# A linear-attention and expert kernel: the last stage's first products put between the last expert pairs, and its first rows loaded ahead

### What does this kernel compute?

```python
def attn(x, Wq, bq, Wk, bk, Wv, bv, Wo, bo):          # B, T, D = 4, 2048, 256; H = 128
    Q, K, V = x @ Wq.T + bq, x @ Wk.T + bk, x @ Wv.T + bv
    A, M = eye(H), zeros(H, H)                          # for each batch
    for q, k, v in tokens:
        s = sum(k * q); u = k / (norm(k) + 1e-6)
        Au = A @ u; denom = 1 + u @ Au
        A = A - outer(Au, Au) / denom
        M = M + outer(v, s * Au / denom)
        o = M @ q
    return O @ Wo.T + bo

def ffn(x, Wg, bg, We, be):                             # 8 experts, the best 2 of each token
    gate = softmax(x @ Wg + bg); keep the 2 largest, divide by their sum
    return sum over the 2 experts e of gate[e] * (We[e] @ x + be[e])

xn = layernorm(x)
out = x + attn(xn, ...) + ffn(xn, ...)
```

### What does the change do?

Pairs are grouped 40 and 32, and the factors are transposed behind pair 25, 26 and 27 of a group (before: 27, 28, 29). The first two `last_panel`, the first `w_transpose` and the first `pt` are issued between the last three pairs, with ScalarE's copies for them. GpSimd makes the mask `upper` and clears `gst` before the first group, and stages the first gates before the scatters of the second. SyncE loads x and the rank-0 rows of the first two chunks as soon as all rank-0 scatters are done and the factors are transposed, and in every chunk x and the rank-0 rows ahead of the rank-1 rows, which have a semaphore of their own; GpSimd's addition waits for the first two alone and stands ahead of the gates' staging, and VectorE adds the rank-1 rows without waiting for that addition. Buffers are moved so that these tiles don't share memory with what is still in use.

```diff
-    FIRST_PAIRS = 42
+    FIRST_PAIRS = 40
-    Y_AFTER = 26
+    Y_AFTER = 24
...
             sp.wait_ge(y_full, len(Y_PARTS) * NJ)
-            for k in range(2):
-                load_x_again(k, k)
+            for s in range(SLOTS):
+                sp.wait_ge(ys_sent[s], uses(s, PAIRS) * 32)
+            load_first(0, 0)
+            load_first(1, 1)
             for s in range(SLOTS):
                 sp.wait_ge(ys_sent[s], uses(s) * 32)
-            load_ys(0, 0)
-            load_ys(1, 1)
+            load_other(0, 0)
+            load_other(1, 1)
             for k in range(K):
                 par = k % 2
                 store_out(k, par)
                 if k + 2 < K:
-                    load_ys(k + 2, par)
-                    load_x_again(k + 2, par)
+                    load_first(k + 2, par)
+                    load_other(k + 2, par)
...
# GpSimd (upper and gst are made ahead of this loop)
+                if j:
+                    pool.wait_ge(gates_split, 1)
+                    stage_gates(0)
                 for n in pairs_of(j):
                     send_back(n)
...
             def add_in(k, par, i):
-                pool.wait_ge(in_loaded[par], i * 48 + 48)
-                gp.tensor_tensor(xin[par][:], xin[par][:], yin[0][par][:], ALU.add).then_inc(in_summed, 1)
+                pool.wait_ge(in_loaded[par], i * 32 + 32)
+                gp.tensor_tensor(xin[par][:], xin[par][:], yin0[par][:], ALU.add).then_inc(in_summed, 1)
...
             for k in range(K - 2):
                 par = k % 2
+                add_in(k, par, k // 2)
                 stage_gates(k + 1)
-                add_in(k, par, k // 2)
...
# ScalarE
                     weigh(n)
+                    if n == RANKS * PAIRS - 3:
+                        act.wait_ge(yt_ready, 2 * (NJ - 1) * K + 4)
+                        keep_w(0, 0, None)
+                        stage_yt4(2, 0)
+                    elif n == RANKS * PAIRS - 2:
+                        keep_wt(0)
+                        keep_w(1, 1, None)
+                        stage_yt4(3, 1)
...
# VectorE
                 dve.wait_ge(out_full, k + 1)
-                dve.wait_ge(in_summed, k + 1)
+                dve.wait_ge(y1_loaded[par], i * 16 + 16)
...
-                v.tensor_tensor(obuf[par][:], pOut[:], yin[1][par][:], ALU.add).then_inc(out_kept, 1)
+                v.tensor_tensor(obuf[par][:], pOut[:], yin1[par][:], ALU.add).then_inc(out_kept, 1)
                 dve.wait_ge(out_kept, k + 1)
+                dve.wait_ge(in_summed, k + 1)
                 v.tensor_tensor(obuf[par][:], obuf[par][:], xin[par][:], ALU.add).then_inc(out_ready, 1)
...
# TensorE
+                    if n == RANKS * PAIRS - 3:
+                        last_panel(0, 0, False)
+                    elif n == RANKS * PAIRS - 2:
+                        last_panel(1, 1, True)
+                        w_transpose(0, 0)
+                    elif n == RANKS * PAIRS - 1:
+                        pt(0)
...
             pe.wait_ge(ys_ready, 2 * RANKS * PAIRS)
-            last_panel(0, 0, False)
-            last_panel(1, 1, True)
-            w_transpose(0, 0)
             gates_transpose(0)
-            pt(0)
             pe.wait_ge(m_zeroed, 2)
```

More of the change, by code:

```diff
@@ L292, in build @@
             sb = sb_in(sm)
+            found = sb("found", [P, 2 * RANKS])
+            table = sb("table", [P, 2 * RANKS], I32)
             we_sb = sb("we_sb", [P, DC, E * D])
             with ExitStack() as sw:
-                sb_in(sw)("pad3", [P, B * P])
                 xs_more = [sb_in(sw)(f"xs{i}", [P, 2, ROW]) for i in range(MAIN_SLOTS, SLOTS)]
+                Wst = [sb_in(sw)(f"Wst{i}", [P, B, P]) for i in range(2)]
+                WT = sb_in(sw)("WT", [P, B, P])
+                PTm = sb_in(sw)("PTm", [P, B, P])
             ring2 = sb("ring2", [P, QT_TILES, D + 4])
+            with ExitStack() as sw:
+                yin0 = [sb_in(sw)(f"yin0_{i}", [P, B, D]) for i in range(2)]
             chosen = sb("chosen", [P, RANKS, NP, E], BF16)
@@ L315, in build @@
             skip = sb("skip", [P, RANKS, E])
-            found = sb("found", [P, 2 * RANKS])
-            table = sb("table", [P, 2 * RANKS], I32)
             twoI = sb("twoI", [P, P])
@@ L403, in build @@
                 sb = sb_in(s3b)
+                with ExitStack() as sw:
+                    xin = [sb_in(sw)(f"xin{i}", [P, B, D]) for i in range(2)]
                 work = sb("work", [P, BLK, BLK])
@@ L409, in build @@
                 YT = [sb(f"YT{i}", [P, B, P]) for i in range(2)]
+                with ExitStack() as sw:
+                    Vs = sb_in(sw)("Vs", [P, B, H])
+                    MT = sb_in(sw)("MT", [P, B, H])
                 LT = [sb(f"LT{i}", [P, B, P]) for i in range(2)]
+                with ExitStack() as sw:
+                    obuf = [sb_in(sw)(f"obuf{i}", [P, B, D]) for i in range(2)]
                 xs = [sb(f"xs{i}", [P, 2, ROW]) for i in range(MAIN_SLOTS)] + xs_more
                 xsT = [sb(f"xsT{i}", [P, 2, DC, P]) for i in range(2)]
+                upper = sb("upper", [P, P])
+                gst = sb("gst", [P, P])
             with ExitStack() as s3:
@@ L428, in build @@
             ps = ps_in(s4)
-            Wst = [sb(f"Wst{i}", [P, B, P]) for i in range(2)]
-            WT = sb("WT", [P, B, P])
-            gst = sb("gst", [P, P])
             gT = sb("gT", [P, P], F32R)
-            Vs = sb("Vs", [P, B, H])
             SD = sb("SD", [P, NP])
-            upper = sb("upper", [P, P])
-            PTm = sb("PTm", [P, B, P])
-            MT = sb("MT", [P, B, H])
             O_hi = sb("O_hi", [P, B, P], F32R)
             O_lo = sb("O_lo", [P, B, P], F32R)
-            yin = [[sb(f"yin{r}_{i}", [P, B, D]) for i in range(2)] for r in range(RANKS)]
-            obuf = [sb(f"obuf{i}", [P, B, D]) for i in range(2)]
-            xin = [sb(f"xin{i}", [P, B, D]) for i in range(2)]
+            yin1 = [sb(f"yin1_{i}", [P, B, D]) for i in range(2)]
             pWT = ps("pWT", [P, B, P])
@@ L445, in build @@
             pOT = ps("pOT", [P, B, P])
-            pM = ps("pM", [P, B, H])
+            pW = ps("pW", [P, B, P])
             pOut = ps("pOut", [P, B, D])
             pG = ps("pG", [P, 512])
-            pW = ps("pW", [P, B, P])
+            pM = ps("pM", [P, B, H])
         weights_loaded = sem("weights_loaded")
@@ L539, in build @@
         v_loaded = sem("v_loaded")
+        y1_loaded = [sem(f"y1_loaded{i}") for i in range(2)]
         in_summed = sem("in_summed")
@@ L583, in pairs_of, with uses @@
             return range(FIRST_PAIRS) if j == 0 else range(FIRST_PAIRS, RANKS * PAIRS)
-        def uses(s):
-            return len(range(s, RANKS * PAIRS, SLOTS))
+        def uses(s, n=RANKS * PAIRS):
+            return len(range(s, n, SLOTS))
         def y_rows(j, h):
@@ L648, in _, with load_first, load_other @@
                     sp.dma_start(GR[:, grp(k), 0:P], v_dram[k]).then_inc(v_loaded, 16)
-            def load_x_again(k, par):
+            def load_first(k, par):
                 sp.dma_start(xin[par][:], x_v[k]).then_inc(in_loaded[par], 16)
-            def load_ys(k, par):
-                for r in range(RANKS):
-                    sp.dma_start(yin[r][par][:], ys_v[r][k]).then_inc(in_loaded[par], 16)
+                sp.dma_start(yin0[par][:], ys_v[0][k]).then_inc(in_loaded[par], 16)
+            def load_other(k, par):
+                sp.dma_start(yin1[par][:], ys_v[1][k]).then_inc(y1_loaded[par], 16)
             def store_out(k, par):
@@ L881, in send_back, with stage_gates @@
                         xs[slot][:, t, x_of(r)], None).then_inc(ys_sent[slot], 16)
+            def stage_gates(k):
+                if not (isinstance(k, int) and k == 0):
+                    pool.wait_ge(gt_full, k)
+                gp.tensor_copy(gst[:, 0:GROWS].rearrange("p (b f) -> p b f", b=B),
+                                      g_parts[:, grp(k)].rearrange("p b a e -> p b (a e)")).then_inc(gates_staged, 1)
+            st.done(gp.memset(upper[:], 1.0))
+            st.done(gp.memset(gst[:], 0.0))
+            st.wait()
+            gp.affine_select(out=upper[:], in_=upper[:], compare_op=ALU.is_ge, fill=0.0, base=0,
+                                    pattern=[[1, P]], channel_multiplier=-1).then_inc(consts_ready, 1)
             for j in range(NJ):
@@ L889, in _ @@
                         gp.memset(LT[par][:], 0.0).then_inc(lt_blank, 1)
+                if j:
+                    pool.wait_ge(gates_split, 1)
+                    stage_gates(0)
                 for n in pairs_of(j):
                     send_back(n)
[L894 to L904, removed]
-            def add_in(k, par, i):
-                pool.wait_ge(in_loaded[par], i * 48 + 48)
-                gp.tensor_tensor(xin[par][:], xin[par][:], yin[0][par][:], ALU.add).then_inc(in_summed, 1)
-            pool.wait_ge(gates_split, 1)
-            stage_gates(0)
-            pool.wait_ge(gates_staged, 1)
+            def add_in(k, par, i):
```

(133 more changed lines are left out.)

### Where does the old version spend its time?

How to read it: one execution, slowest core, us unless ns; L and a number is a source line. 1 busy time by engine, 2 the same in 40 slices (tenths; PEclk the granted TensorE clock), 3 DMA queues, 4 the chain that set the end, 5 groups by cost and what they waited for, 6 DMA issues and landing times. The chain is left out here.

```text
span 767.2 us, 16467 instructions
## 1 busy us (share of the span) xinstructions
PE 702.3 (92%) x5389; PEld 603.9 (79%) x5389; DVE 516.8 (67%) x1214; ACT 415.1 (54%) x962; POOL 409.0 (53%) x445
## 2 busy tenths in 40 slices
PE   6889888968999999899999999999899987989995
PEld 3566655757998898798878878788788856989995
DVE  4888858689558857986589935144399823666664
ACT  4778757748649745983045545544046543444441
POOL 4004777567788879700247777720057775334442
PEclk9999999989999999999879999999789997999997
DMA  9512654302322270000156667740038866679996
GB/s 287 211 41 77 187 162 141 126 15 86 109 86 71 99 206 30 1 3 1 36 156 203 198 208 209 202 117 0 1 101 252 257 204 214 216 243 312 309 308 220
DMA packets 96894, 113.24 MB, mean 148 GB/s; under 512 B 8908, under 2 KB 87352, under 8 KB 96568
## 3 DMA queue, kind: packets, MB, share of 16 engines
q1 hardware_dynamic: 83000, 74.43, 33.3%
q0 software_dynamic: 13824, 37.91, 13.6%
HBM read 59.71 MB, written 52.59 MB: 146 GB/s over the span
## 5 line engine op out<-in xcount | busy, mean ns | idle before, releaser
L879 POOL DMA_INDIRECT ys<-xs x144 | 150.5, 1045 | 77.8 <-ACT xs L927 46.1
L738 POOL DMA_INDIRECT rows<-ring,place x128 | 126.3, 987 | 43.7 <-issue 41.8
L1770 PE MATMUL pYb<-we_sb,xsT 128*128 x576 | 144.7, 394 | 2.2 <-issue 1.4
L1770 PEld LDWEIGHTS pYb<-we_sb,xsT 128*128 128x128 f32 x576 | 103.9, 195 | 22.8 <-issue 11.6
L927 ACT ACTIVATE xs<-pYb,xs 128x256 f32<-128x256 f32 x144 | 60.5, 471 | 78.1 <-PE pYb L1770 78.1
L1592 PE MATMUL qb<-wq,qx 128*128 128x392 f32 x256 | 91.5, 507 | 7.2 <-DVE qkv L1180 7.2
L1382 DVE SCALAR_TENSOR_TENSOR Vr<-bank,twoI 128x512 f16<-128x512 f32 x123 | 74.8, 677 | 12.5 <-PE bank L1690 12.5
L1592 PEld LDWEIGHTS qb<-wq,qx 128*128 128x128 f32 x256 | 48.0, 195 | 42.0 <-issue 11.6
L927 ACT ACTIVATE xsT<-pYb 128x512 f32<-128x512 f32 x72 | 43.0, 598 | 56.6 <-PE pYb L1758 56.5
L908 POOL TENSOR_TENSOR xin<-xin,yin 128x1024 f32<-128x1024 f32 x16 | 38.9, 2432 | 64.0 <-DMA xin<-in_x 58.9
L927 ACT ACTIVATE Xr<-bank 128x512 f16<-128x512 f32 x100 | 56.8, 612 | 14.3 <-PE bank L1703 12.2
(11 more groups left out here) (242 smaller groups left out, 1603.0 us busy)
## 6 DMA issues: line engine op xcount, KB each, us to landing
xs<-rows SPq DMA_DIRECT2D x144, 129.0 KB, 2.8
yin<-ys SPq DMA_DIRECT2D x32, 512.0 KB, 5.9
ring<-in_x SPq DMA_DIRECT2D x16, 512.0 KB, 8.7
xin<-in_x SPq DMA_DIRECT2D x16, 512.0 KB, 6.4
out<-obuf SPq DMA_DIRECT2D x16, 512.0 KB, 3.4
v_dram<-qkv SPq DMA_DIRECT2D x16, 256.0 KB, 2.6
GR<-v_dram SPq DMA_DIRECT2D x16, 256.0 KB, 4.0
ys<-xs POOLq DMA_INDIRECT x144, 3.3
```

What stands on the lines that cost most here:

```text
L738: gp.indirect_dma_start(rows[r], bass.IndirectOffsetOnAxis(ap=place[:, q, r, t:t + 1], axis=0), ring[q % 3][:, t, columns(r)], None).then_ ...
L879: gp.indirect_dma_start(ys[r], bass.IndirectOffsetOnAxis(ap=xs[slot][:, t, id_of(r)].bitcast(I32), axis=0), xs[slot][:, t, x_of(r)], None) ...
L1770: ins = mm(pYs[n % 2][:, t], xsT[n % 2][:, t, c], we_sb[:, c, bass.ds(at, D)], start=(c == 0), stop=(c == DC - 1))
```

### How long did it take before?

| | |
|---|---|
| time, median of 3 runs | 771.95 us (770.88 to 772.14) |
| the profiled execution's own time | 768.96 us |
| its span | 767.2 us |
| mean granted TensorE clock | 0.959 |
| busy: TensorE matmul, VectorE, ScalarE, GpSimd | 702.3, 516.8, 415.1, 409.0 us |
| GpSimd scatters `ys<-xs` | 144, 1045 ns each |
| GpSimd additions `xin<-xin,yin` | 16, 2432 ns each |

### What was predicted before the run?

It took GpSimd's lagging scatters to bound the handover, and busy TensorE with full DMA engines the steady part. 5 us from an earlier first output plus 5 us from smoother first chunks made 10 us: 762 us, range 756.5 to 768.5.

### Did it help?

The edit saved 1.2% of the run time.

The changed kernel takes 762.4 us in the median of 4 runs (758.70 to 762.62) (4 runs of the kernel before: 771.41 us, 769.12 to 772.14). The ratio is 0.9877, with a 95% interval of 0.984 to 0.9914: faster by 1.2%. The profiled execution took 762.57 us, its span is 760.8 us, 6.4 us less than the span before. Single executions differ by some us in the part ahead of the last stage: in the traces of four kernels here whose code is the same up to there, the panels begin between 483.32 and 487.52 us.

The account below looks back on a forecast made before the run.

Parts of the forecast that it names:

- The products are moved out of the path: Handover to the last stage: first four products, about 3.5 us, done while GpSimd lags; ready near 639.5, first output full near 647.
- The last scatter ends about 1 us later, near 645: Second group: panels start 4.3 us earlier, but four more scatters add 5.3 us, so scattering ends about 1 us later.
- the first output added near 650: Start of the last stage: second rank's rows land near 650, allowing the addition there, 5 us earlier than 655.28.
- the 4.3 us from two pairs fewer in the first group: First group: two pairs moved behind the panels, 24 of 111 matmuls in 20 us, start the panels 4.3 us earlier.
- the sum's first term: Start of the last stage: first output added near 650 instead of 655.28, worth 5 us.
- Hardly anything to win in the steady part, 6.74 us a chunk: Steady last stage: stores 6.74 us a chunk, TensorE busy and DMA engines full; removing GpSimd's addition from the chain wins little.
- 5 us from the ragged first chunks: First chunks of the last stage: their unevenness costs some 5 us more and should mostly smooth out.
- The risk that was named: Last stage: gates behind a load-waiting addition stall TensorE about 1 us in 14 chunks, later scatter eats start: 776 us; slower 0.07.

### Why the time was right and the sum behind it only in part

**The time.** Forecast were 762 us, 756.5 to 768.5, faster with 0.88; measured were 762.4 us against 771.4. The gain of 1.2% was called, with its size. The forecast was added up from two terms: 5 us by an earlier first output, and 5 us by chunks behind it that would run more evenly. The runs bear out the first; the second came near as a number, but not in the way that was told.

**The main cause.** GpSimd is the last to finish the expert pairs: it scatters one tile in 1.26 us and ends its scatters 8 to 10 us after TensorE's last pair (644.13 and 635.81 before, 648.17 and 637.81 after). Before, everything that opens the last stage hung on its last scatter: the gates, the mask, and the loads of both ranks' rows; the first output was stored 16.0 us after that scatter. With the change the first output needs only two things behind that scatter, GpSimd's sum (done at 650.55) and the rank-1 rows, which come last (653.5), and the first store is issued 8.9 us after it, 7.1 us less. In the four other traces that keep both parts named next, it is 8.8 to 9.0 us. Two parts do this together, and each was taken out alone: with the first rows loaded after all scatters the kernel took 767.48 us (0.9978 of the kernel before, first store 14.8 us after the last scatter), and with the first gates and the mask staged after the scatters 765.96 us (0.9948, first store 14.3 us after it). The intervals of these two, 0.996 to 0.9996 and 0.9924 to 0.9971, lie above that of the change, 0.984 to 0.9914. Whether the two alone, without the rest of the change (the moved buffers, the separate semaphore of the rank-1 rows), give all of it was not tried.

**"The products are moved out of the path" (the prediction's first step).** The times were right: the products were forecast to end near 639.5 and the first output to be full near 647; they came at 638.7 and 646.7. But they were no part of the gain. Put back behind the last pair, they cost nothing that shows in the median: 761.83 us, 0.991. In its trace TensorE then waits less for the second gates (0.17 instead of 4.09 us), and the first addition waits for the rank-1 rows either way. Getting TensorE ready earlier could win only up to its next wait, and here the next wait took all of it.

**"The last scatter ends about 1 us later, near 645" and the first output added near 650.** In the profiled execution it came 4.0 us later (it began at 643.17 before and 647.21 after), and the first addition stands at 653.61. The four scatters more were sized right (5.3 us forecast; the second group's scatters take 80.6 us before and 85.6 after). The term that failed in this execution is the 4.3 us from two pairs fewer in the first group: the panels began only 1.35 us earlier, at 487.31. It is this one execution and not the rule: from the first pair to the panels it took 101.2 us, and in five other traces with 40 pairs 97.8 to 99.0 us, against 103.0 and 103.9 with 42. In those five the last scatter begins 257.5 to 258.9 us after the first pair, against 257.5 before the change: later by nothing to 1.4 us, as forecast. With 42 pairs put back the kernel took 761.28 us, 0.9901, so a gain or loss by the split does not show. The rows' landing was sized nearly right: from the end of the last scatter to the first addition it takes 5.4 us (648.17 to 653.61), where the prediction had 5. Counted from the last scatter, the first addition came 5.7 us earlier than before (12.1 and 6.4 us after its start); with a scatter about 1 us later that is near the 5 us of the sum's first term.

**"Hardly anything to win in the steady part, 6.74 us a chunk".** The stores before stood 6.74 us apart, but TensorE needs 6.91 us for a chunk in both kernels. Those stores were making up a lag: the one at 689.62 came 5.35 us after TensorE's gates of the next chunk (684.27), the one at 743.52 only 2.87 us after (740.65). So the 6.74 us were no floor.

**"5 us from the ragged first chunks", which should smooth out: this step failed, and its number came near by luck.** Of the 6.4 us between the two profiled spans, 1.7 us had come by the first addition and 4.7 us behind it. But the ragged chunks did not go away. Before, two chunks took 8.46 and 7.99 us, while VectorE waited 20.7 us in all for GpSimd's sums; after, two others took 8.60 and 7.48 us, behind TensorE's wait of 4.09 us for the second chunk's gates. From the second gates to the last TensorE took 98.5 us before and 98.2 after, so only 0.3 us came from there. The 4.7 us are 1.4 us in the first chunk's second addition (2.65 us before, 1.22 after) and 3.3 us from the first store to the end (108.0 and 104.7 us), of which 1.8 us lie behind the last gates.

These 3.3 us are not clear of what single executions differ by: in the five other traces with the new order of the loads the same stretch takes 104.9 to 110.6 us. The order of the loads could have a part in it. With the loop's loads and waits put back to the old order, on the variant that stages the gates first, the trace keeps TensorE's even chunks from the third gates on, but takes 3.9 us more behind the last gates; the time, 765.05 us (0.991) beside 762.07 us (0.9901), does not tell the two apart. So of the 9.0 us between the timed medians up to 7.1 us, at the start of the stage, are accounted for, and what gives the rest stays open.

**The risk that was named**, gates staged behind an addition that waits for loads, with 1 us in each of 14 chunks. In the trace of the change it is real at two places only: 4.09 us at the second chunk and 0.41 us at the fourth. Taking it away won nothing that shows: with the gates staged first TensorE got them 2.1 us earlier, then waited 3.04 us for VectorE, which stood before the rank-1 rows, and the kernel took 762.07 us. But it can cost time: in the trace with the products put back, of an execution of 767.89 us, such waits of up to 1.94 us stretch chunks to 9.02 and 8.69 us.

### What carries over to other kernels?

Where a stage opens behind a lagging engine, list all that hangs on that engine's last instruction and take away everything but the one true dependence; preparing the engine that is ready first won nothing here beyond the next wait. Read an engine's floor from its own instructions in a stretch without waits, not from the distance of the stores, which may be closing a gap. Measure a shift of work in several executions, or from a mark inside the trace: here one execution's early part was 3 us off, and the stretch from the first store to the end differed by up to 5.9 us among traces. When a sum comes out right, check each of its terms by a mark of its own: here one of two was right in size and wrong in cause.

### What did the runs show of the hardware?

A VectorE addition or multiplication with both inputs in SBUF took longer here where a GpSimd addition on SBUF was under way. Before, the second addition of the first chunk took 2.65 us beside GpSimd's `xin` of 655.75 to 658.11, and 1.22 to 1.23 us in the other chunks. After the change the scaling of V (`Vs`) meets GpSimd's addition in 11 of the 16 chunks, where it takes 1.85 to 2.76 us:

```profile
669.67 2.36 POOL L917 TENSOR_TENSOR xin<-xin,yin 128x1024 f32<-128x1024 f32 x1 [2.84 <-DMA yin<-ys]
```

```profile
L1533 DVE TENSOR_TENSOR Vs<-GR,SD x16: 680/2084/2761, 630.2 to 746.8; 128x512 f32 x12, 128x512 f32<-128x512 f32 x4
```

Minimum, median and maximum of the 16 are 680, 2084 and 2761 ns; before, the median was 681. The first addition of a chunk, with one input in PSUM, takes 1.22 to 1.23 us throughout. The Trainium skill ("SBUF — State Buffer", section "SBUF: two separate sides") says that GpSimd and a VectorE instruction with two SBUF inputs share a port pair that is "an exclusive lock, not a bandwidth split"; the trace agrees, the 2.65 us ending 1.08 us after GpSimd's addition. Where VectorE began just ahead, GpSimd's addition was the longer one: before, `Vs` took its 0.68 us at 675.21, and the `xin` of 675.27 took 2.85 us, beside 2.35 us at 669.65. After the change the longer `Vs` cost nothing in this trace, where the chain runs through TensorE alone. Before, the longer second addition delayed the first store by 1.4 us, and in the trace with the products put back two second additions of 3.2 us stand on the chain of waits.

A wait of 4.09 us of TensorE was followed by the lower of its two clock levels, 1.2 instead of 2.4 GHz, for most of the next 4 us: the granted clock was 0.99 from 646 to 651 us, 0.59 from 651 to 655 and 1.00 from 655 to 660, and the chunk took 8.60 us (gates at 650.81 and 659.41) instead of 6.91.
